# Cross-attention: key tiles added in pairs on GpSimd and VectorE before the sums of the softmax

## What was changed

The exponentials of key tiles 0 and 1, and then of 2 and 3, are added in place once both have been used for values: heads 0 to 2 on GpSimd in one instruction, head 3 on VectorE. A tile then has two groups of sums (over key tiles 1 and 3) in place of four. The second is made one step later. The sums are read by ScalarE three steps after the tile's maxima and not two. The orders of work on ScalarE, VectorE, GpSimd and SyncE are shifted to suit. For the last tile alone, VectorE inverts the full sums in two halves, with no way through DRAM, and GpSimd multiplies and adds in two halves.

```diff
+    LAST = NS * ROUNDS - 1
+    POOLED = 3
...
+        def pair(pt, r, heads):
+
+            return pt[:, 2 * r + 1, heads, :], pt[:, 2 * r, heads, :]
...
-                    if old:
-                        store_sums(back(g, s, 3, NS))
                     if not tail:
...
                     if old:
+                        store_sums(back(g, s, 3, NS))
                         load_few(back(g, s, 3, NS))
...
-                straight(step, NS, ROUNDS, 4)
+                straight(step, NS, ROUNDS, 3)
                 for i in range(2):
-                    sp.wait_ge(o_st[i], 16 * NS * ROUNDS // 2)
+                    c = slice(i * E // 2, (i + 1) * E // 2)
+                    sp.wait_ge(o_ok, LAST + i + 1)
+                    sp.dma_start(sh.d_x2[LAST * P:(LAST + 1) * P, c], o[:, LAST % 2, c]).then_inc(o_st[LAST % 2], 16)
...
+                def add(t, r):
+                    pool.wait_ge(val_ok, 2 * t + r + 1)
+                    a, b = pair(pt, r, slice(0, POOLED))
+                    pool.tensor_tensor(a, a, b, ALU.add).then_inc(add_ok, 1)
...
                     if more:
+                        invert(*ahead(g, s, 2))
+                    two_back = known(first, s, 2) and not (tail and s >= 2)
+                    if two_back:
+                        add(k - 2, 0)
+                    if more:
                         low(1, *ahead(g, s, 2))
-                        invert(*ahead(g, s, 2))
-                    if known(first, s, 4) and not (tail and s >= 4):
+                    if known(first, s, 4) and not (tail and s >= 3):
                         scale(g, s, k, first)
+                    if two_back:
+                        add(k - 2, 1)
                     if more:
                         low(0, *ahead(g, s, 2))
...
+                for i in range(2):
+                    c = slice(i * E // 2, (i + 1) * E // 2)
+                    pool.wait_ge(recip_ok, LAST + i + 1)
+                    pool.tensor_tensor(o[:, p, c], pv[:, p, c], rsum[:, p, c], ALU.mult).then_inc(scaled_ok, 1)
+                    pool.wait_ge(scaled_ok, LAST + i + 1)
+                    pool.tensor_tensor(o[:, p, c], o[:, p, c], sh.acc[:, LAST - HT, c], ALU.add).then_inc(o_ok, 1)
...
-                    if i == KT - 1:
+                    if i % 2:
                         mm.then_inc(val_ok, 1)
 
-                def sums(k, s, first, d, i):
+                SUMS = {9: (2, 0), 1: (3, 1)}
+
+                def sums(k, s, first, d, r):
 
-                    if i == 0 and known(first, s, d + 1):
+                    if r == 0 and known(first, s, d + 1):
                         pe.wait_ge(sum_rd, k - d)
+                    i = 2 * r + 1
+                    pe.wait_ge(add_ok, 2 * (k - d) + r + 1)
+                    if POOLED < HH:
+                        pe.wait_ge(vadd_ok, 2 * (k - d) + r + 1)
...
-                        if j % HH in (1, 3):
+                        if j % HH == 1:
                             d, i = (2, j // HH + 1) if j < 3 * HH else (1, 0)
                             if known(first, s, d) and not (tail and s >= d):
-                                if j % HH == 1:
-                                    values(k, g, s, first, d, i)
-                                else:
-                                    sums(k, s, first, d, i)
+                                values(k, g, s, first, d, i)
+                        if j in SUMS:
+                            d, r = SUMS[j]
+                            if known(first, s, d) and not (tail and s >= d):
+                                sums(k, s, first, d, r)
...
                             if known(first, s, d + 1) and h == 0:
-                                act.wait_ge(sum_ok, KT * (k - d - 1) + i + 1)
+                                n = 2 * (k - d - 1) + i // 2 + 1
+                                if i % 2:
+                                    act.wait_ge(sum_ok, n)
+                                else:
+                                    act.wait_ge(add_ok, n)
+                                    if POOLED < HH:
+                                        act.wait_ge(vadd_ok, n)
...
-                        if j == 11 and more:
+                        if j == 10 and more:
                             high(0, *ahead(g, s, 2))
-                        if known(first, s, 2) and not (tail and s >= 2):
-                            if j == 10:
-                                read_values(k, s, first)
-                            if j == 12:
-                                read_sums(k, g, s, first)
+                        if j == 11 and known(first, s, 2) and not (tail and s >= 2):
+                            read_values(k, s, first)
+                        if j == 2 and known(first, s, 3) and not (tail and s >= 3):
+                            read_sums(k, g, s, first)
...
+                def add(t, r):
+                    dve.wait_ge(val_ok, 2 * t + r + 1)
+                    a, b = pair(pt, r, slice(POOLED, HH))
+                    dve.tensor_tensor(a, a, b, ALU.add).then_inc(vadd_ok, 1)
...
                             t = ahead(g, s, 2)
-                            if m == 2:
+                            if m == 0:
                                 statistics(*t)
-                            if m == 4:
+                            if m == 1:
                                 aggregate(*t)
                                 variance(*t)
-                            if m == 8:
+                            if m == 6:
                                 normalise(*t)
+                        if POOLED < HH and m in (4, 12) and known(first, s, 2) and not (tail and s >= 2):
+                            add(k - 2, m // 8)
...
+                for i in range(2):
+                    c = slice(i * E // 2, (i + 1) * E // 2)
+                    dve.reciprocal(rsum[:, p, c], ssum[:, p, c]).then_inc(recip_ok, 1)
```

More of the change, by code:

```diff
@@ L1242, in cross_attention @@
         t_ok, exp_ok = sem("scores_t_ready"), sem("exp_ready")
-        val_ok, sum_ok = sem("values_ready"), sem("sums_ready")
+        val_ok, sum_ok = sem("value_pairs_done"), sem("sum_pairs_done")
+        add_ok, vadd_ok = sem("pair_added_pool"), sem("pair_added_dve")
         pv_rd, sum_rd = sem("values_read"), sem("sums_read")
@@ L1339, in step @@
                     k = NS * g + s
-                    old = known(first, s, 3) and not (tail and s >= 3)
-                    if known(first, s, 4) and not (tail and s >= 4):
+                    old = known(first, s, 3) and not (tail and s >= 2)
+                    if known(first, s, 4) and not (tail and s >= 3):
                         load_inverses(back(g, s, 4, NS))
-                    if old:
-                        store_sums(back(g, s, 3, NS))
                     if not tail:
@@ L1372, in _ @@
                 strips(sp, 0, 1)
-                straight(step, NS, ROUNDS, 4)
+                straight(step, NS, ROUNDS, 3)
                 for i in range(2):
-                    sp.wait_ge(o_st[i], 16 * NS * ROUNDS // 2)
+                    c = slice(i * E // 2, (i + 1) * E // 2)
+                    sp.wait_ge(o_ok, LAST + i + 1)
+                    sp.dma_start(sh.d_x2[LAST * P:(LAST + 1) * P, c], o[:, LAST % 2, c]).then_inc(o_st[LAST % 2], 16)
+                sp.wait_ge(o_st[0], 16 * NS * ROUNDS // 2)
+                sp.wait_ge(o_st[1], 16 * (NS * ROUNDS // 2 + 1))
             @block.gpsimd
@@ L1422, in _ @@
                 pool.memset(mrow[:, :, :], 0.0).then_inc(mrow_set, 1)
-                straight(step, NS, ROUNDS, 4)
+                straight(step, NS, ROUNDS, 3)
+                p = LAST % 2
+                pool.wait_ge(pv_rd, LAST + 1)
+                pool.wait_ge(o_st[p], 16 * (LAST // 2))
+                for i in range(2):
[4 more added lines that the diff above has]
+                    pool.tensor_tensor(o[:, p, c], o[:, p, c], sh.acc[:, LAST - HT, c], ALU.add).then_inc(o_ok, 1)
             @block.tensor
@@ L1462, in values @@
                                        stop=(i == KT - 1), tile_position=(0, XD * h))
-                    if i == KT - 1:
+                    if i % 2:
                         mm.then_inc(val_ok, 1)
-                def sums(k, s, first, d, i):
-                    if i == 0 and known(first, s, d + 1):
+                SUMS = {9: (2, 0), 1: (3, 1)}
+                def sums(k, s, first, d, r):
+                    if r == 0 and known(first, s, d + 1):
                         pe.wait_ge(sum_rd, k - d)
+                    i = 2 * r + 1
+                    pe.wait_ge(add_ok, 2 * (k - d) + r + 1)
+                    if POOLED < HH:
+                        pe.wait_ge(vadd_ok, 2 * (k - d) + r + 1)
                     for h in range(HH):
                         c = slice(XD * h, XD * (h + 1))
-                        mm = pe.matmul(b_sum[c, :], sh.onesf[:, :], pt[:, i, h, :], start=(i == 0),
-                                       stop=(i == KT - 1), tile_position=(0, XD * h))
```

(21 more changed lines are left out.)

## What the kernel has to compute

```python
def _L0_xattn_ref(q, k, v):
    b, d, m = q.shape                       # 8, 256, 512
    c, h = v.shape[1], 8
    qh = q.reshape(b * h, d // h, m)
    kh = k.reshape(b * h, d // h, -1)
    vh = v.reshape(b * h, c // h, -1)
    scale = 1.0 / jnp.sqrt(jnp.asarray(d // h, dtype=q.dtype))
    qk = jnp.einsum('bdm,bdn->bmn', qh, kh) * scale
    sm = jax.nn.softmax(qk, axis=-1)
    ret = jnp.einsum('bmn,bcn->bcm', sm, vh)
    return ret.reshape(b, c, m)
...
x = x + _L0_xattn_ref(_layernorm(x, axis=-1), ctx_2048, ctx_2048)
```

## The kernel as it stood

| what | value |
|---|---|
| time, median of 3 runs | 2204.82 us (2202.39 to 2205.17) |
| profiled execution: its time, its span | 2207.68 us, 2206.0 us |
| TensorE busy over the span | 2038.4 us (92%) |
| VectorE, ScalarE, GpSimd busy | 1468.3, 1259.6, 886.4 us |
| one full step of attention, 1856.20 to 1873.80 us | 17.60 us |
| last store of attention issued | at 2032.58 us |

### One profiled run, no edit

One profiled execution on the slowest core, in us unless ns is written; L12 is line 12 of the kernel. 1 busy time (PEld: TensorE's weight loads), 2 busy tenths in 40 slices (PEclk: granted clock), 3 DMA queues, 4 the chain that ended last, 5 costly groups with the idle time before them and its releaser, 6 DMA issues. The chain is left out here.

```text
span 2206.0 us, 28741 instructions
## 1 busy us (share of the span) xinstructions
PE 2038.4 (92%) x9864; PEld 1549.9 (70%) x9864; DVE 1468.3 (67%) x2205; ACT 1259.6 (57%) x2499; POOL 886.4 (40%) x691
## 2 busy tenths in 40 slices
PE   5898968999999999988999999999997899996798
PEld 4676857888888888876888888888885333331677
DVE  5886856676776776765776776777773767761653
ACT  3454546565665665654665665665662467774432
POOL 1232433543543543543535535535533123321542
PEclk9999989999999999999999999999998799998899
DMA  5142324121223221242521223311213768762523
GB/s 156 52 148 74 96 85 139 53 79 51 63 91 96 63 76 54 62 125 96 153 77 53 82 57 97 96 56 55 82 39 95 200 192 229 213 181 65 171 90 102
DMA packets 197839, 222.97 MB, mean 101 GB/s; under 512 B 17984, under 2 KB 124608, under 8 KB 197440
## 3 DMA queue, kind: packets, MB, share of 16 engines
q1 hardware_dynamic: 197264, 220.36, 33.9%
q10 hardware_dynamic: 432, 0.79, 0.2%
HBM read 176.53 MB, written 44.56 MB: 100 GB/s over the span
## 5 line engine op out<-in xcount | busy, mean ns | idle before, releaser
L1096 DVE SCALAR_TENSOR_TENSOR s_cb<-s_b_hs,convp,s_cb 128x510 f32<-128x510 f32 (+2 forms) x384 | 286.8, 747 | 358.2 <-ACT s_cb L973 348.3
L1044 POOL TENSOR_TENSOR s_h_lo<-s_hf,s_h_hi 128x512 fp32r<-128x512 f32 x128 | 170.5, 1332 | 419.6 <-ACT s_h_hi L982 419.4
L973 ACT ACTIVATE s_cb<-s_b_hs,convp 128x512 f32<-128x512 f32 x128 | 99.4, 776 | 342.0 <-PE s_b_hs L171 341.9
L1029 POOL TENSOR_TENSOR s_w_lo<-s_raw,s_w_hi 128x512 fp32r<-128x512 f32 x128 | 196.5, 1556 | 152.3 <-ACT s_w_hi L942 152.2
L1604 DVE TENSOR_REDUCE x_mx<-x_b_s 128x1 f32<-128x512 f32 x256 | 168.3, 686 | 89.2 <-PE x_b_s L1435 88.7
L961 ACT ACTIVATE s_lm<-s_csl,cs 128x128 f32<-128x128 f32 x512 | 199.9, 390 | 0.0
L1539 ACT ACTIVATE x_pt<-x_b_t 128x512 f32<-128x512 f32 x256 | 148.2, 597 | 78.4 <-PE x_b_t L1448 74.6
L597 DVE SCALAR_TENSOR_TENSOR b_cb<-b_pin,convp,b_cb 128x510 f32<-128x510 f32 (+2 forms) x192 | 142.8, 744 | 51.7 <-ACT b_cb L510 47.1
L171 PE MATMUL s_b_hs<-x_hi,s_w_hi 128*128 128x512 f32 x512 | 141.9, 399 | 38.1 <-POOL s_w_lo L1029 16.5
L874 PE MATMUL s_b_out<-s_o_hi,s_h_hi 128*128 128x512 f32 x504 | 150.4, 420 | 8.5 <-DVE acc L1084 8.5
L918 PE MATMUL s_b_y<-s_lm,s_xt 128*128 128x256 f32 x512 | 152.3, 379 | 0.0
(11 more groups left out here) (216 smaller groups left out, 4734.2 us busy)
## 6 DMA issues: line engine op xcount, KB each, us to landing
s_raw<-in_winT SPq DMA_DIRECT2D x128, 256.0 KB, 4.3
s_csl<-decay_rows SPq DMA_DIRECT2D x128, 256.0 KB, 3.7
s_raw<-in_woutT SPq DMA_DIRECT2D x64, 256.0 KB, 4.2
cbt_rows<-b_cbt SPq DMA_DIRECT2D x16, 768.0 KB, 4.1
s_cbt<-cbt_rows SPq DMA_DIRECT2D x32, 384.0 KB, 5.1
b_raw<-in_winT SPq DMA_DIRECT2D x32, 256.0 KB, 4.9
x_stack_q<-query_hi SPq DMA_DIRECT2D x32, 256.0 KB, 5.8
m_raw<-in_gu SPq DMA_DIRECT2D x32, 256.0 KB, 3.0
```

The lines of the kernel that those rows point to most:

```text
L1029: pool.tensor_tensor(w, src, hi.bitcast(F32), ALU.subtract).then_inc(lo_ok, 1)
L1044: pool.tensor_tensor(h_lo[:, s2 // HPG, s2 % HPG, :], hf[:, s2 % 2, :], h_hi[:, s2 // HPG, s2 % HPG, :].bitcast(F32), ALU.subtract).then_i ...
L1096: dve.scalar_tensor_tensor(out=o, in0=two(b_hs[s % 2][:, :])[:, :, 0:S - d], scalar=sh.convp[:, bass.ds(j, 1), CTAPS - 1 - d], in1=o, op0= ...
```

## Measured

The kernel now needs 1.7% more time.

The kernel after took 2239.07 us (median, 2238.81 to 2249.39), the kernel before 2203.61 us in the same comparison: 35 us more, ratio 1.0173 with a 95% interval of 1.0142 to 1.0203. It is slower, where 2182 us was forecast. The profiled execution after has a span of 2237.5 us.

The account below looks back on a forecast made before the run. TensorE was taken to bound the attention step, with VectorE setting the pace in some quarters after the change. 2204.8 us less 18 us (1.3 us in each of 14 steps) and 5 us at the end gave 2182 us, range 2168 to 2199.

Parts of the forecast that it names:

- Two groups are worth 2.1 us a step: Full attention step: two removed groups of sums, 1.06 us of TensorE each, would let TensorE allow about 15.5 us.
- VectorE's additions at 0.77 us each: Attention step: VectorE adds one head twice a tile, 0.77 us each, raising its busy time from 12.57 to 14.1 us.
- VectorE setting the pace where an addition and the normalising meet: Those quarters of a step: VectorE has some 3.9 us of work against TensorE's 3.1, so a step takes 16.3 us.
- The late split, the SyncE queue and DMA: Near step end: GpSimd's last row split follows the second addition; SyncE's stores and strip loads queue behind it, DMA at 0.82.
- The forecast's way to be slower: Attention steps: late split delays strips and few sums, GpSimd's adds hold back exponentials; 1 us more a step, about 2214 us; slower 0.07.
- 5 us at the end: Last tile's tail, 13.6 us: four DMA round trips and groups go, a 3.8 us addition comes; 5 us gained.

## Looking back

### Why the prediction was wrong

The mechanism forecast was that TensorE fills the step, so that taking two of its four groups of sums would shorten a step by 2.1 us, of which a busier VectorE would leave 1.3 us, and that the end would gain 5 us: 2182 us. The kernel took 2239 us, 35 us more than before.

**The main cause.** TensorE was full before, and VectorE and ScalarE just kept up with it in every stretch of two maxima and one group. The change gives stretches in which they don't keep up, and lays additions in VectorE's path that stand still while GpSimd works. Two parts of similar size were measured. The new order of work, with the additions all but removed, took 2218.4 us: 18.5 us more than the kernel before with just the same two groups left out (2199.8 us). The additions then cost 20.7 us more, to 2239.1 us, and cutting GpSimd's alone gave back as much (2218.5 us) as cutting both. Against both stands a gain from TensorE's shorter work of only 5 us. The two parts are not quite clean: with both additions cut to 16 columns, VectorE's still took 0.50 us in the mean and its normalising 0.89 us, so some standing still is in the first part too.

**"Two groups are worth 2.1 us a step": the first step that failed.** Left out of the kernel before, with nothing in their place, they brought the kernel from 2204.9 to 2199.8 us. In a full step TensorE's busy time fell by 1.6 us, and the step by 0.6 us, from 17.6 to 17.0 us. An engine that is busy for 99.8% of a step bounds it only until the next one does, and here two others were next within each quarter of a step, though they had 5 and 4 us free in the mean.

**VectorE's additions at 0.77 us each: mis-sized.** The row that they were taken from is a mean over 20 additions of another stage, of which 18 took 0.69 us and two 1.42 us. The timeline of the kernel before has one of the two, begun 0.16 us behind a GpSimd instruction and ended 0.55 us behind its end:

```profile
1580.01 1.03 POOL L1052 TENSOR_TENSOR s_sqsum<-s_hf 128x512 f32<-128x512 f32 x1
1580.17 1.42 DVE L1141 TENSOR_TENSOR s_hf<-s_hf,s_sg 128x512 f32<-128x512 f32 x1
```

In the step they took 1.99 us in the mean, and up to 2.73 us; the normalising went from 0.54 to 1.53 us. VectorE's busy time in a step was 16.92 us instead of 14.1. An addition of 16 columns still took 2.20 us, until GpSimd's ended; with GpSimd made to start behind VectorE, and VectorE's additions and normalising placed earlier in the step, the whole addition took 0.70 us and the kernel 14.6 us less (2224.5 us; the wait and the places were not tried apart). The Trainium skill, page "SBUF — State Buffer", section "Who interferes with whom", has this as a rule: a VectorE instruction with two SBUF inputs (beside a GpSimd instruction that reads SBUF), or one in a 2-port mode, which a `tensor_scalar` can enter, contends with GpSimd for a shared port pair, "and it's an exclusive lock", while `tensor_reduce` never contends. The trace agrees in all three: 2.72 us for the addition, 1.53 us for the normalising (a `tensor_scalar`), 682 ns for the maximum as ever. The Trainium skill says in the same section that the order of start decides who waits, and here GpSimd lost too: 3.95 instead of 3.47 us for its addition where VectorE's was 0.04 us ahead.

**The clock: a term that was missing.** The forecast let TensorE pause without a price. In one step of the changed kernel it was busy for 0.85, 1.33 and 1.03 us of three stretches of 2 us; in the third the granted clock went from 1.00 to 0.50, and the step took 22.15 us instead of the 19.44 us of its neighbour. The neighbour has the same two waits and stayed at 1.00, so a wait doesn't by itself decide it. An estimate of the share: the nine full steps from 1799.84 to 1989.22 us took 21.04 us in the mean, the two of them at granted clock 1.00 took 19.44 and 19.45 us, and a step before took 17.64 us; of the 3.4 us lost, 1.8 us are there at full clock and 1.6 us come with the lower one. In the run with both additions all but removed, two steps of the same work took 18.07 us at granted clock 1.00 and 19.78 us at 0.91. The kernel before had shown it: in its first steps a VectorE memset of 1.76 us makes TensorE wait for 1.69 us once, the clock is 0.92, and the step takes 20.89 us where the next, without the memset, takes 17.65 us at 1.00. So 1.8 us of delay cost 3.2 us.

```profile
1783.69 1.76 DVE L1636 MEMSET x_stack_k<- 32x2048 f32 x1 [0.48 <-issue]
1786.24 0.51 PE L1435 MATMUL x_b_s<-x_stack_k,x_stack_q 96*128 96x512 f32 x1 [1.69 <-DVE x_mx L1604]
```

```profile
1782.10:1802.99 20.89, 19.12 (x104) 7.15 (x100) 14.50 (x27) 13.41 (x24) 5.61 (x5) 0.92 0.71 191
1802.99:1820.64 17.65, 17.61 (x104) 6.78 (x100) 12.61 (x26) 13.46 (x25) 5.64 (x5) 1.00 0.80 225
```

The Trainium skill, page "TensorE: Matmul & The Clock Gate", section "A second HAM failure mode: psum-queue depth-cycling", tells of a kernel whose short pauses between groups make the clock go back and forth; the trace agrees that the clock goes back and forth here, and the single pauses ahead of the fall shown were of 1.3 to 1.5 us.

**VectorE setting the pace where an addition and the normalising meet: right, and too small.** 3.9 us of work were counted for a quarter of the step with four maxima. From the start of the addition to the end of the normalising it took 5.4 us (1869.09 to 1874.46) with two of the maxima alone. Placing sums right behind values, which the forecast did not price, costs up to 9.7 us: so much came back when they stood between the values, at the same work, with the second group also made a step earlier.

**The late split, the SyncE queue and DMA: not the cause here, but the next limit.** The forecast's way to be slower was that VectorE waits for the few sums behind a late queue. In the changed kernel DMA was busy for 0.70 of the full steps against 0.82 before, and neither TensorE nor VectorE waits for it in them. But the change stores the sums behind the loads of the next tile's keys and queries (the strips) and not ahead of them, with the load of the compact form right behind the store: between 1800 and 1960 us the SyncE queue waited 42.4 us for that store to land, and in the kernel before not once. VectorE came to its inversion later still. Where it was quicker it did wait for the loaded sums: 14.0 us in that stretch with GpSimd made to start behind it, and 15.5 us with the sums between the values and hardly any additions.

**5 us at the end: none came.** From the last full step to the first load of the experts it took 39.4 us, against 38.8. The DRAM transfers of the last tile went, but the last sums waited 3.23 us for GpSimd's addition, and two inversions of 256 columns took 3.36 us.

Open: run with its sums between the values and hardly any additions, the new order still takes 8.8 us more than the old one without the two groups (2208.6 against 2199.8 us). Part of it is seen in the trace: of its full steps at granted clock 1.00, one took 16.91 us, where VectorE waited 0.84 us for the loaded sums, and one 20.38 us, where it waited 3.82 us. How much this costs in all, and what its other moves (statistics, normalising, the reads of values and sums) cost, was not taken apart; no kernel was run with the store of the sums ahead of the strips again. Nor was a kernel run that keeps the clock up by other means, so the clock's share comes from like steps of one kernel, not from a kernel of its own.

### What to carry to other kernels

Before work is taken from the engine that is full, look for who is next in each short stretch between its waits, not in the mean of a step; leaving the work out alone, unreplaced, is the cheapest run and gives the ceiling of the gain. Work moved to VectorE and GpSimd at once is priced by whether the two overlap on SBUF, and a wait that makes one start behind the other, with places in the step to suit, can be worth more than it costs. If TensorE is full and at full clock, a new pause of a microsecond or two may cost more than its length (3.2 us for 1.8 here) or no more (the neighbouring step), so give the forecast a term for it. And a wait that one engine's lateness hides, here that for a store to land, shows once that engine is made faster: look at the queue's own waits too.

### What the runs showed of the hardware

- An instruction of 16 columns on VectorE took between 0.165 and 2.22 us, by whether a GpSimd addition of 3.48 us was under way. Its length shows as busy time, so a busy VectorE may be a waiting one.
- GpSimd's one addition of 1536 columns took 3.47 us, less than three of its subtractions of 512 at 1.28 us.
- Two waits of TensorE of 1.3 to 1.5 us each, their ends 2.65 us apart, were followed in one step by a fall of the granted clock from 1.00 to 0.50 and in the next by none.
- VectorE's reciprocal of 128x256 took 3.36 / 2 = 1.68 us, against 0.69 us for an addition of 128x512. The compact form of 16 columns took 0.24 us. The Trainium skill, page "VectorE: DVE Perf Modes", section "First, the fixed hardware budget", calls the reciprocal an iterative divide with a repeat count of 8; the trace agrees that it is far slower for a column, by (1.68 / 256) / (0.69 / 512) = 4.9 times.
